# State-space convolution: B and C as one part of 128 partitions

## What was changed

B and C become one part of 128 partitions, B in the lower 64 and C in the upper 64. The matmul, the evictions, the taps and the tanh run on three parts instead of four; the counts of the semaphores follow. The silu still has four steps: the third reads the lower half of the last part, the fourth reads its upper half and writes C to the lower 64 partitions, where it stood before. The weights of the convolution are laid out accordingly on the host.

```diff
-        PARTS = [(0, 0, P), (1, P, P), (2, 2 * P, NS), (3, 2 * P + NS, NS)]
+        PARTS = [(0, 0, P), (1, P, P), (2, 2 * P, P)]
+        NQ = len(PARTS)
...
-            for q in range(4):
+            for q in range(NQ):
                 conv_in(FIRST, q)
...
-                    if not last:
+                    if not last and i < NQ:
                         conv_in(g, i)
...
             def tanh(g, q):
                 w = PARTS[q][2]
-                act.wait_ge(S("m_conv_tap"), g * 12 + (12 + 3 * (q + 1)))
+                act.wait_ge(S("m_conv_tap"), g * 9 + (9 + 3 * (q + 1)))
...
-                    if not last:
+                    if not last and i < NQ:
                         seed(g, i)
                     if not last and i >= 1:
                         tanh(g, i - 1)
                     if i >= 1:
                         tail(i - 1)
                 if not last:
-                    tanh(g, 3)
                     rows(g)
...
             def silu(g, q):
-                w = PARTS[q][2]
-                dve.wait_ge(S("m_conv_tanh"), g * 4 + (4 + q + 1))
+                at = min(q, NQ - 1)
+                rows = slice(0, P) if q < 2 else slice((q - 2) * NS, (q - 1) * NS)
+                dve.wait_ge(S("m_conv_tanh"), g * NQ + (NQ + at + 1))
...
-                dve.scalar_tensor_tensor(conv_out[0:w, q, :], conv_tanh[0:w, q, :], 1.0, conv[0:w, q, :],
+                dve.scalar_tensor_tensor(conv_out[0:P if q < 2 else NS, q, :], conv_tanh[rows, at, :], 1.0, conv[rows, at, :],
                                          ALU.add, ALU.mult).then_inc(S("m_conv"), 1)
...
-            for q in range(4):
+            for q in range(NQ):
                 for k in range(HALO):
                     tap(FIRST, q, k)
             for q in range(4):
...
-                    if not last:
+                    if not last and i < NQ:
                         tap(g, i, 0)
...
                     if not last:
-                        tap(g, i, 2)
+                        if i < NQ:
+                            tap(g, i, 2)
                         if i:
                             silu(g, i - 1)
...
-    for q, c0, w in ((0, 0, P), (1, P, P), (2, 2 * P, NS), (3, 2 * P + NS, NS)):
+    for q, c0, w in ((0, 0, P), (1, P, P), (2, 2 * P, P)):
         cw[:w, q], cb[:w, q] = a["L1_ffn_conv_w"][c0:c0 + w], a["L1_ffn_conv_b"][c0:c0 + w]
```

More of the change, by code:

```diff
@@ L986, in conv_in @@
                     on_chunk(pe, g, "m_rows", 3)
-                    pe.wait_ge(S("m_conv_seed"), g * 4 + (4 + q))
+                    pe.wait_ge(S("m_conv_seed"), g * NQ + (NQ + q))
                     pe.sem_inc(S("seen"), 1)
@@ L1098, in seed @@
                 if g is not FIRST:
-                    act.wait_ge(S("m_conv_tap"), g * 12 + 3 * (q + 1))
+                    act.wait_ge(S("m_conv_tap"), g * 9 + 3 * (q + 1))
                     act.copy(conv_raw[:, q, 0:HALO], conv_raw[:, q, 512:512 + HALO]).then_inc(S("m_halo"), 1)
-                    act.wait_ge(S("m_halo"), g * 4 + (q + 1))
-                    act.wait_ge(S("m_conv"), g * 4 + (q + 1))
-                act.wait_ge(S("m_conv_in"), g * 4 + (4 + q + 1))
+                    act.wait_ge(S("m_halo"), g * NQ + (q + 1))
+                    act.wait_ge(S("m_conv"), g * 4 + (q + 1 if q < 2 else 4))
+                act.wait_ge(S("m_conv_in"), g * NQ + (NQ + q + 1))
                 bank = conv_bank(g, q)
@@ L1266, in tap @@
                 if k == 0:
-                    dve.wait_ge(S("m_conv_seed"), g * 4 + (4 + q + 1))
+                    dve.wait_ge(S("m_conv_seed"), g * NQ + (NQ + q + 1))
                 else:
-                    dve.wait_ge(S("m_conv_tap"), g * 12 + (12 + 3 * q + k))
+                    dve.wait_ge(S("m_conv_tap"), g * 9 + (9 + 3 * q + k))
                 dve.scalar_tensor_tensor(conv[0:w, q, :], conv_raw[0:w, q, k:k + 512], conv_w[0:w, q, k:k + 1],
@@ L1518, in program @@
         last = {name: NT + 2 for name in CHUNKS} | {
-            "m_conv_in": 4 * NG, "m_conv_raw": 4 * NG, "m_conv_seed": 4 * NG, "m_conv_tap": 12 * NG,
-            "m_conv_tanh": 4 * NG, "m_conv": 4 * NG, "m_cb": NG, "m_cb_masked": NG, "m_halo": 4 * (NG - 1),
+            "m_conv_in": NQ * NG, "m_conv_raw": NQ * NG, "m_conv_seed": NQ * NG, "m_conv_tap": 9 * NG,
+            "m_conv_tanh": NQ * NG, "m_conv": 4 * NG, "m_cb": NG, "m_cb_masked": NG, "m_halo": NQ * (NG - 1),
             "m_zd": NT, "m_z_tanh": NT, "m_z_gate": NT, "m_dt_raw": NT, "m_dt_bias": 2, "m_dt_abs": 1,
```

## What the kernel has to compute

```python
zxbcdt = x @ W_in
z, xBC, dt = jnp.split(zxbcdt, [D_INNER, D_INNER + CONV_DIM], axis=-1)   # 256, 384, 4 columns
xp = jnp.pad(xBC, ((0, 0), (D_CONV - 1, 0), (0, 0)))
conv = conv_b + sum((xp[:, k:k + L, :] * conv_w[:, k] for k in range(D_CONV)))   # D_CONV = 4
xBC = jax.nn.silu(conv)
xh, Bmat, Cmat = jnp.split(xBC, [D_INNER, D_INNER + D_STATE], axis=-1)   # 256, 64, 64 columns
...
Y_diag = jnp.einsum('bcln,bcsn,bhcls,bcshp->bclhp', Cc, Bc, Lmat, xdt)
states = jnp.einsum('bcln,bhcl,bclhp->bchpn', Bc, decay_states, xdt)
...
Y = (Y_diag + Y_off + xh * D[:, None]).reshape(Bsz, L, D_INNER)
```

## Where the time went without the edit

| | us |
|---|---|
| time before, median of 3 runs (lowest to highest) | 1016.23 (1015.99 to 1017.48) |
| profiled execution, its own time | 1017.77 |
| its span | 1016.0 |
| PE busy | 927.3 (91%) |
| DVE busy | 786.5 (77%) |
| ACT busy | 605.4 (60%) |
| POOL busy | 221.9 (22%) |
| DVE, taps of the convolution (L1270), 48 instructions | 39.3 |

### Its profile

The page is one execution under the profiler, slowest core; times in us unless marked ns, Lnnn a source line. Parts: engine busy times, 40 slices in busy tenths (PEclk is TensorE's granted clock), DMA queues, the critical chain, the costliest instruction groups (busy, mean ns, idle before and its releaser), DMA issues.

```text
span 1016.0 us, 16830 instructions
## 1 busy us (share of the span) xinstructions
PE 927.3 (91%) x5679; PEld 741.4 (73%) x5679; DVE 786.5 (77%) x1620; ACT 605.4 (60%) x1126; POOL 221.9 (22%) x192
## 2 busy tenths in 40 slices
PE   6999999989988889887999999999989999976798
PEld 5998777669975545556667878787779999932467
DVE  4897799848978886873457999999748999688751
ACT  5795688857735444423024888888677787524230
POOL 2001366000013475542200122220000000036600
PEclk9998999999999997878999999999989999989989
DMA  9920322100000000001002111120000000030001
GB/s 198 212 45 2 109 104 103 42 1 1 2 1 1 1 1 1 1 5 38 1 1 68 63 62 62 67 98 13 1 1 1 2 2 2 15 148 0 1 1 42
DMA packets 29410, 38.54 MB, mean 38 GB/s; under 512 B 4672, under 2 KB 25808, under 8 KB 27280
## 3 DMA queue, kind: packets, MB, share of 16 engines
q1 hardware_dynamic: 21024, 29.28, 8.8%
q0 software_dynamic: 8320, 8.39, 5.0%
HBM read 44.87 MB, written 1.18 MB: 45 GB/s over the span
## 4 chain that ended last, share of the span: by engine, by line
PE 63%; DVE 21%; issue 8%; ACT 4%; DMA 2%; POOL 1%; DVEq 0%; ACTq 0%; SPq 0%; POOLq 0%
PE ps L448 22%; PE ps L702 14%; DVE h_parts L861 5%; PE ps L1418 4%; DVE big L871 4%; PE ps L318 3%; DVE big L1270 2%; DMA adjT<-in_adjT 2%; PE ps L1662 1%; PE ps L1061 1%; PE ps L422 1%; PE ps L326 1%; PE ps L990 1%; DVE stats L272 1%; PE ps L763 1%
## 5 line engine op out<-in xcount | busy, mean ns | idle before, releaser
L448 PE MATMUL ps<-G,big 128*128 128x129 f32 x2048 | 234.5, 275 | 1.3 <-DVE big L574 1.1
L448 PEld LDWEIGHTS ps<-G,big 128*128 128x128 f32 x2048 | 231.1, 192 | 2.5 <-DVE big L574 2.5
L574 DVE SCALAR_TENSOR_TENSOR big<-big,F,adjT 128x512 f32<-128x512 f32 x256 | 184.2, 747 | 29.6 <-PE ps L448 6.9
L702 PE MATMUL ps<-h_parts,w_parts 128*128 128x512 f32 x576 | 163.4, 393 | 7.3 <-DVE h_parts L861 7.1
L510 ACT ACTIVATE big<-ps,KF 128x512 f32<-128x512 f32 x256 | 157.6, 704 | 18.4 <-DVE big L574 14.1
L702 PE MATMUL ps<-hT_parts,w_parts 128*128 128x512 f32 x576 | 164.0, 395 | 0.5 <-PE ps L745 0.5
L871 DVE TENSOR_TENSOR big<-big 128x512 f32<-128x512 f32 x192 | 142.0, 743 | 10.0 <-ACT big L790 7.9
L861 DVE TENSOR_TENSOR h_parts<-big,h_parts 128x512 fp32r<-128x512 f32 x192 | 144.9, 756 | 1.1
L783 ACT CAST h_parts<-big 128x512 fp32r<-128x512 f32 x192 | 118.5, 617 | 37.9 <-DVE big L871 37.8
L790 ACT ACTIVATE big<-ps,b_T 128x512 f32<-128x512 f32 x192 | 130.9, 686 | 15.8 <-PE ps L702 14.9
L702 PEld LDWEIGHTS ps<-h_parts,w_parts 128*128 128x128 f32 x576 | 106.6, 188 | 37.8 <-issue 8.5
(11 more groups left out here) (300 smaller groups left out, 1194.3 us busy)
## 6 DMA issues: line engine op xcount, KB each, us to landing
big<-comb_L SPq DMA_DIRECT2D x14, 1024.0 KB, 5.0
adjT<-in_adjT POOLq DMA_DIRECT2D x8, 1024.0 KB, 31.4
expert_in<-in_L_ffn_W SPq DMA_DIRECT2D x16, 256.0 KB, 5.0
adjT<-in_L_hyinT SPq DMA_DIRECT2D x1, 2336.0 KB, 10.0
expert_in<-in_L_ffn_W SPq DMA_DIRECT2D x16, 128.0 KB, 4.4
x<-in_x SPq DMA_DIRECT2D x4, 256.0 KB, 4.5
adjT<-in_L_hyoutT SPq DMA_DIRECT2D x1, 1024.0 KB, 5.0
out<-x SPq DMA_DIRECT2D x4, 256.0 KB, 2.3
```

Source lines behind the costliest of these rows:

```text
L448: mm = pe.matmul(ps[:, b0 + i // 2, i % 2 * VC:(i % 2 + 1) * VC], PR[:, j % SLOTS, i * P:(i + 1) * P], G[:, sign, j, :], start=(j == 0 and ...
L574: dve.scalar_tensor_tensor(PR[:, j % SLOTS, :], scaled[:, j % AHEAD, :], F[:, sign, j:j + 1], adjT[:, j, c * 512:(c + 1) * 512], ALU.min i ...
L702: mm = pe.matmul(out, w[p], xs[q], start=flags["first"] and step == 0, stop=flags["first"] and step == 2, skip_group_check=not flags["first"])
```

## Timing with the edit

Change in run time: -0.92%.

| | us |
|---|---|
| before, median of 4 runs (lowest to highest) | 1016.11 (1015.56 to 1017.48) |
| after, median of 4 runs (lowest to highest) | 1007.18 (1004.51 to 1009.03) |
| ratio, 95% interval | 0.9908 (0.9892 to 0.9925) |
| profiled execution, its own time | 1004.51 |

The change saves 8.9 us.

What follows compares the result with a forecast made beforehand. The prediction took whatever comes last before each serial turn to set the state-space stage. Gains of 2, 1.4, 2.0 and 1.97 us sum to 7.4, less 0.4 for waits, giving 1009.2 us, 8 in 10 between 1004.5 and 1013.2.

Steps and rivals of the forecast that it cites:

- A wider part costs no more: VectorE taps on 128 partitions cost as much as on 64 (844 against 803 ns); moving C should not lengthen the silu.
- Four earlier turns, 7.4 us less 0.4: State-space stage: gains ahead of the loop and in three groups sum to 7.4 us, less 0.4 for waits that reappear.
- 2 us ahead of the loop: Ahead of the loop three of twelve taps in a row go; 2 us of their 2.4 counted as gain.
- 1.4 in the first group: First group's turn: TensorE idles 0.46 us before transposing and its filler ends 1.07 us sooner; about 1.4 us gained.
- 2.0 in the second: Second group's turn: TensorE idles 1.11 us, so VectorE's three taps, about 2.0 us, are gained whole.
- 1.97 in the third: Third group's turn: no TensorE idle time in the trace, so the gain is the removed matmul, 1.97 us.
- VectorE and TensorE both have to get shorter: At the loop's turns: not all tap time reaches the end, because TensorE runs filler matmuls right up to the turn.
- TensorE's missing matmul: The fourth part's 512-column matmul, gone from each turn: 1.07 us in the first group, 1.97 us in the third.
- its danger: Second group: TensorE's clock falls a group earlier, costing 5.5 us and half the first; about 1017.5 us; chance of slower 0.05.
- the clock could give some back: TensorE's clock could as well stay up longer and return some time; no size or chance given.
- 9 in 10 for a gain: Whole kernel: chance 0.9 of being faster, 0.05 within 0.2%, 0.05 slower.
- its sum of 7.0 us: State-space stage: the four gains of 7.4 us less 0.4 for reappearing waits, leading to 1009.2 us.

## Afterwards

### Why the prediction was right, and which of its terms were not

The main cause of the 8.9 us is that VectorE has twelve taps, 8.0 us of its busy time, less to do ahead of the four turns at which the next group's transposes wait for its last silus. With those taps alone left out of the old kernel the time fell by 6.6 us to 1010.56 (ratio 0.9935, 0.9916 to 0.9954). With them alone put back into the new kernel the gain was gone (1015.71 us; 0.9991, 0.9975 to 1.0007), although the fourth matmul, evictions and tanh were still absent. How the rest divides between the other engines and the clock is known by estimate only.

**A wider part costs no more: right.** The forecast took the 64-partition taps to cost what 128-partition ones cost, and the silu that moves C down to cost nothing. Half as many series on twice the partitions took VectorE's taps from 39.3 us for 48 to 31.3 for 36. Narrow silus took 677 ns as a mean before; after, the one that stays in place takes 677 and the one that moves C 687. The Trainium skill, page "Vector Engine (DVE) Microarchitecture Reference", section 3.8, says that an instruction of 33 to 64 partitions can write the lower or the upper half wherever it reads; the kernel does that, and the 10 ns are all that it shows as a price.

**Four earlier turns, 7.4 us less 0.4: right where the clock was equal.** The forecast had 2 us ahead of the loop, 1.4 in the first group, 2.0 in the second and 1.97 in the third. The traces show 1.97, 1.53 and 1.83 for the first three, at equal clock to 0.01. The third group shows 3.64 us, with a granted 0.80 in place of 0.74, and no two runs with and without the change have it at one clock.

**VectorE and TensorE both have to get shorter: right in kind, mis-sized.** The forecast gave TensorE's missing matmul 1.07 us in the first group and the whole 1.97 us in the third. In the third no run bears that out: with the taps gone and 52 filler matmuls added, which held the clock at 1.00, keeping the fourth matmul and its evictions made it 0.1 us longer (31.86 against 31.74). Elsewhere the sizes are these, in us:

| stretch (granted clock) | before | taps alone left out | matmul and evictions alone left out | both |
|---|---|---|---|---|
| ahead of the loop (1.00) | 17.97 | 17.13 | 18.11 | 16.00 |
| first group (0.94) | 30.36 | 32.44, at 0.84 | 29.62 | 28.83 |
| second group (0.94 to 1.00) | 32.91 | 31.19 | 32.83 | 31.08 |

Ahead of the loop neither alone gives much and both give 1.97 us: there the filler waits behind ScalarE's evictions, and it starts 1.1 us earlier when the fourth is gone. The forecast counted its 2 us there as taps; the number came out, but the taps alone gave 0.84. In the first group the matmul and evictions alone give 0.74 us: before, VectorE waited 0.84 us there for the fourth eviction. In the second group the taps give 1.7 us and all the rest 0.1. The 32.83 is from a run with the taps put back and the fillers added (without fillers it was 35.69 at a granted 0.86); the 31.19 was taken at a granted 1.00, but the changed kernel took 31.08 there at 0.95 and at 1.00. For whole kernels there is an estimate from a straight line of time on mean granted clock through 73 runs of eight kernels. At one clock of 0.960 the taps alone are worth 3.4 us, the matmul and evictions alone nothing, both together 6.4. The same four kernels with fillers give 5.6, 1.6 and 7.1. So the taps are the larger share by either, and the two engines' shares can't be told apart more closely; that the second counts only once VectorE is out of its way is shown ahead of the loop alone.

**The clock: it went the way that had no price.** The forecast named as its danger that TensorE, with less to do, would drop to the lower clock sooner, and put a time to that; that the clock could give some back it said without a number. The mean granted clock rose from 0.958 (30 runs) to 0.963 (4 runs). By that line's slope of 0.6 us per 0.001 that is about 3 us, so by this estimate some 6 us of the gain are shorter work and some 3 the clock. The trace shows where: the last group, unchanged by the edit, went from 27.44 us at a granted 0.73 to 23.31 at 0.89, and takes 22.24 at 1.00 in both kernels when fillers are added. The forecast's 9 in 10 for a gain were right and its sum of 7.0 us was short by 1.9; by the estimate the clock makes up the missing part. The sum left the clock out, so that it fell on the gaining side was luck. TensorE lost a matmul but also waits: with the taps put back into the new kernel it stood idle 0.6 to 2.3 us ahead of the transposes, in the new kernel itself 0.56 us once. That these waits are what lowers the clock is argued, not shown; no run moved the waits alone. Nor can they be all of it: with the taps alone left out of the old kernel TensorE waited at none of the three turns of the loop, and yet the first group ran at 0.84 where it had 0.94 before. Why the mean clock rose stays open.

The Trainium skill, page "TensorE: Matmul & The Clock Gate", section "What's actually happening", says that the throttled state is the default and that activity releases it. The runs with fillers agree: 52 added matmuls raised the last group's clock from 0.73 to 1.00 before the change and from 0.89 to 1.00 after it. With the taps put back into the new kernel it rose only from 0.70 to 0.78.

### What to carry to other kernels

Where two engines end within a microsecond of each other ahead of a turn, the idle time of the one that is ready first is a first guess of what shortening the other can give, and no bound: in the second group TensorE idled 1.11 us ahead of the transposes, and leaving out VectorE's taps alone gave 1.7. Shorten each engine alone and then both: ahead of the loop the taps alone gave 0.84 us, the matmul and evictions alone nothing, both together 1.97. Here a tap on 64 partitions took about as long as one on 128 (means of 803 and 844 ns), so two half-filled series on one tile were worth merging, though the last step has to move one half. Where a stage runs at two clocks, compare kernels by groups at the same granted clock, and test with fillers in idle places how much of a difference is the clock's.

### What the runs showed of the hardware

Fifty-two matmuls more, put where TensorE often stood idle, made the kernel before 4.5 to 5.5 us faster (0.9956) and the changed one 3.4 us faster (medians 1007.18 to 1003.74). The granted clock of the third and the last group rose with them, from 0.74 and 0.73 to 0.87 and 1.00 in the kernel before and from 0.80 and 0.89 to 1.00 and 1.00 in the changed one. Within one kernel runs spread as widely: in the changed one with the taps put back and the fillers added, 1018.33 us at a mean granted 0.955 and 1010.50 at 0.966.
